# Tables of each engine's order in place of a scheduler, in a four-layer attention kernel on 8 cores

## The chip, the cores and the metric

The kernel runs on the 8 cores of one Trainium2 chip, as one program with different inputs on each core. The metric is the device time of the slowest core in microseconds. Before the change it is 318.7 us, the median of 3 runs (317.86 to 319.06).

## The reference

Four transformer layers of width 128 with 16 heads of 8 are applied in turn to `x` (2 samples of 512 tokens). Cut to what matters:

```python
# layer 0: gated self-attention, cross-attention on 77 context tokens, GELU MLP
x = x + gate_a * (softmax(q @ k.T * scale) @ v) @ W_proj        # 512 x 512 scores, 16 heads
x = x + cross_attn(ln(x), ctx);   x = x + gate_m * mlp(ln(x))
# layer 1: self-attention in windows of 64, cross-attention that keeps the 16 largest scores, SwiGLU MLP
top_s, top_i = lax.top_k(scores, 16);  attn = softmax(top_s)
# layer 2: masked self-attention with rotary positions, masked cross-attention, GELU MLP
# layer 3: cross-attention
```

Each layer norms its input, modulates it with a conditioning vector, and adds its results to `x`.

## The kernel before

Each core returns 128 of the 1024 token rows (4 cores share a sample). The first two layers are computed for all 512 tokens of the sample on every core, the last two for the core's own 128 alone, except that layer 2 needs keys and values of all 512.

The work is cut into seven attention stages: SELF0, CROSS0 (layer 0), WINDOW, TOPK16 (layer 1), SELF2, CROSS2 (layer 2), CROSS3 (layer 3). Through the first four, and up to the keys of SELF2, four streams `b` = 0 to 3 of 128 tokens run side by side; from SELF2 on there is one stream, so that every step needs the one before it. A piece is a tuple of a kind, a unit (stage, stream) and numbers. In the text `ex.s3b3.0` is the first `ex` of stage 3 (TOPK16), stream 3. The kinds that the text uses:

- `mx`: a score matmul of SELF0 (L1557) of which VectorE (DVE) takes the row maxima (L1359); `m`, `mT`: the maxima are split and turned, and a DMA puts them beside the queries.
- `tk`: scores of a block of heads (L1597 in the cross stages); DVE searches them (the minimum, L1366; in TOPK16 the sixteen largest, by MAX8 and MATCH_REPLACE8, L1378 to L1390 and L1186), and ScalarE (ACT) takes exponentials (L1104). `keep`: GpSimd (POOL) clears all but the sixteen (L921, L922). `tkend`: the last half of a search.
- `ex`: in SELF0 the scores again, with exponentials on ACT; in the others a turn of the probabilities on TensorE (L1444) and a copy to memory by ACT (L1007) or DVE (L1262).
- `pv`: probabilities times values; `save`, `oT`, `onT`, `proj`: the sums saved, turned, normed, turned, and projected.
- `ln`, `hT`, `q`, `k`, `v`: norm, turn, and projections of the next stage. `ha`, `hb`, `down`: the MLP (L1636, L1650). `ha` of layer 1 uses Silu, other exponentials use Exp, and ScalarE loads a table (L989) at each change.

TensorE, VectorE, ScalarE and GpSimd each run a list of pieces in order (`PE_ORDER`, `DVE_ORDER`, `ACT_ORDER`, `POOL_ORDER`), and wait on semaphores for what a piece needs. So a piece that waits holds all that stand behind it on its engine. The lists come from `program()`, a list scheduler that runs when the file is loaded: it holds one queue for each stream and engine in a fixed order, a cost for each step (`steps`), hops between engines (`HOP`), and picks the next piece by its earliest start and a rank (`RANK`, `KIND_RANK`, `HASTE`). One rule (`mate`, `MATED`) puts a second `tk` of the same stream right behind the first one.

The scheduler also gives each scored piece one of 6 PSUM banks (`BANK_OF`), and a number of columns of zeros (`FILL`). `keep_warm` (L1460) multiplies these zeros into the piece's bank just before the piece, 512 columns to a matmul, so that TensorE is busy where the plan has it wait. The plan's rule for them is

```python
fill[x] = 32 * max(0, min(FILL_MOST, int((start - free["T"]) * FILL_PART / FILLER)))
```

with `FILL_PART` 0.5 and `FILLER` 0.0135 us for 32 columns: half of the planned wait is filled.

Of the kernel before, what the change touches and what calls it, by code (L numbers as in the profile page):

```python
# [12 lines left out]

# [40 lines left out]


# [17 lines left out]

# [4 lines left out]

# [56 lines left out]

# [103 lines left out]
def post(s, b):  # L239
# [7 lines left out]
    if s == NSTAGE - 1:  # L247
# [17 lines left out]
ALONE = ("mod", "cn", "cnx", "cT", "ck", "cv", "kb", "gate")  # L265

AFTER = {"cT": ("cnx",), "ck": ("cT",), "cv": ("cT",), "cnx": ("cn",), "kb": ("ck",)}

NEEDS = {"ln": ("proj", "down"), "lnx": ("ln",), "hT": ("ln", "lnx"), "k": ("hT",), "ks": ("hT",), "q": ("hT",),
         "qs": ("hT",), "v": ("hT",), "stack": ("k", "ks", "q", "qs"), "kstack": ("stack",), "qstack": ("stack",),  # L270
         "m": ("mx",), "mT": ("m",), "save": ("pv",), "oT": ("save",), "onT": ("oT",), "proj": ("onT",), "ha": ("hT",), "hb": ("ha",),
         "down": ("ha", "hb")}


def steps(x):


    name, s = x[0], x[1][0] if x[0] not in ALONE else None
    n = TQ[s] if s is not None else 1
    if name in ("ln", "lnx", "hT", "k", "ks", "v") and s == SELF2:  # L280
        n = TH
    if name == "tk":
        turn, search, exps = {WINDOW: (0.62, 0.33, 0.79), TOPK16: (0.51, 2.3 if x[2] == 0 else 3.05, 0.83),
                              SELF2: (0.43, 0.6, 0.59), CROSS2: (0.64, 0.51, 0.83)}.get(s, (0.51, 0.51, 0.83))
        return [("T", turn), ("V", search), ("S", exps)]
    if name == "ex":
        return [("T", 0.22), ("S", 0.49)] if s == SELF0 else [("T", 0.22 if s == WINDOW else 0.44),
                                                              (item_reader(x), 0.48 if item_reader(x) == "S" else 0.61)]
    if name in ("q", "k") and s == WINDOW:
        return [("T", 0.86), (reader(x), 1.0 if reader(x) == "S" else 0.62)]  # L290
    if name == "ln":
        return [("V", 0.62 * n), ("P", 1.36 if norm_on_pool(s) else 0.55)]
    if name == "v":
        return [("T", 0.22 * n), ("V", 0.34 if s == WINDOW else 0.2 if s == SELF2 else 0.6)]
    if name == "pv":
        return [("T", {SELF2: 1.04, CROSS2: 0.41, CROSS3: 0.41}.get(s, 0.62))]
    return {"lnx": [("V", 0.3)], "hT": [("T", 0.11 * n), ("S", 0.34)],
            "q": [("T", 0.22), (reader(x), 0.25)], "k": [("T", 0.22), ("V", 0.21)],
            "ks": [("T", 0.22), ("V", 0.54)], "qs": [("T", 0.22), ("V", 0.54)],
            "stack": [("V", 1.06 if s and x[1][1] else 2.1)],  # L300
            "kstack": [("T", 0.65), (reader(x), 0.5)], "qstack": [("T", 0.65), (reader(x), 1.2)],
# [6 lines left out]
            "gate": [("T", 0.86), ("V", 0.6)]}[name]  # L308
# [14 lines left out]
def needs_of(stream):  # L323


    last, before, within = {}, {}, {}
    items = []
    for x in stream:
        name, u = x[0], x[1] if len(x) > 1 else None
        s, b = u if isinstance(u, tuple) else (None, None)  # L330
        before[x] = [last[n] for n in NEEDS.get(name, ()) if n in last]
        within[x] = []
        if name == "mx":
            before[x].append(("qstack", BOTH, x[2] // 2))
        if name in AFTER:
            before[x].append(AFTER[name])
        if name == "pv" and s == SELF0:
            before[x].append(("v", BOTH))
        if name == "tk" and s in CTX_OF:
            before[x] += [("kb", CTX_OF[s]), ("cv",)]  # L340
        if name == "hT" and u and s in (CROSS0, WINDOW) and not x[2] == (s == WINDOW):
            before[x].append(("mod", len(MOD_PIECES) - 1))
        if name == "onT" and s in (SELF0, WINDOW):
            before[x].append(("gate", NGB - 1))
        if name == "tk":
            before[x] += [last[n] for n in ("q", "k") if n in last]
            if x[2] >= PQ_SLOTS[b]:
                within[x].append(("S", ("ex", u) + item_range(s)[x[2] - PQ_SLOTS[b]], "T"))
        if name == "keep":
            after = ("tk", u, x[2] + 1) if x[2] < NBLOCKS[s] - 1 else ("tkend", u)  # L350
            within[x] += [("P", after, "V"), ("P", ("tk", u, x[2]), "S")]
        if name == "ex":
            if s == SELF0:
                before[x].append(last["mT"])
            elif s == TOPK16:
                before[x].append(("keep", u, block_of(x)))
            else:
                before[x].append(("tk", u, block_of(x)))
            items.append(x)
            if len(items) > RING[b]:  # L360
                within[x].append((item_reader(x), pv_of(items[-1 - RING[b]]), "T"))
        if name == "pv":
            before[x] += items_of(x)
        if name == "k" and s == SELF2:
            before[x] += [("pv", (SELF0, o), G - 1, T - 1) for o in range(NS)]
        if name == "tk" and s == SELF2:
            before[x] += [("qstack", (SELF2, 0), 1)] + [("kstack", (SELF2, o), 1) for o in range(NS)]
        last[name] = x
    return before, within


def program():

    streams = [[x for s in range(SELF2) for x in (prep(s, b) if s else []) + probabilities_of(s, b) + post(s, b)]
               + prep(SELF2, b) for b in range(NS)]
    streams += [list(ASIDE), list(STACKS)]
    streams[0] += [x for s in range(SELF2, NSTAGE) for x in (prep(s, 0) if s > SELF2 else [])
                                            + probabilities_of(s, 0) + post(s, 0)]  # L380
    before, within = {}, {}
    for stream in streams:
        for all_, own in zip((before, within), needs_of(stream)):
            all_.update(own)
    queues = {(b, e): [(x, k) for x in streams[b] for k, (engine, _) in enumerate(steps(x)) if engine == e]
              for b in range(len(streams)) for e in "TVSP"}
    progress = {x: n / len(stream) for stream in streams for n, x in enumerate(stream)}
    free = dict.fromkeys("TVSP", 0.0)
    order = {e: list(FIRST) for e in "TVSP"}
    events = {"P": [], "D": []}  # L390
    ended, whole, fill = {}, {}, dict(FIRST_FILL)
    banks = [[0.0, None] for _ in range(BANKS)]
# [1491 lines left out]
```

## Time and profile before

| | before |
|---|---|
| median of 3 runs | 318.7 us |
| the profiled execution: span of the slowest core | 317.3 us |
| spans of the 8 cores | 313.4 to 317.3 us |
| TensorE busy | 286.1 us (90%), 3034 matmuls |
| VectorE, ScalarE, GpSimd busy | 214.0, 201.0, 89.2 us |
| chain that ended last, by engine | PE 51%, DVE 25%, ACT 11%, POOL 6% |

The span of the profiled execution is 1.4 us below the median of the runs. TensorE's busy time has the zeros of L1460 in it. Times in the views are counted from the span's start; line numbers are those of the kernel before.

### The profile page before, as it was taken

Reading aid. Unit: us, or ns where it says so; the run is one execution under the profiler, and the core shown is the slowest. Engines: PE = TensorE matmul, PEld = TensorE weight load, DVE = VectorE, ACT = ScalarE, POOL = GpSimd, SP = SyncE. Lnnn points to the kernel's source line nnn. Section 1 sums busy time; section 2 is a strip of 40 time slices with the busy share of each in tenths; the row PEclk is TensorE's granted clock in tenths of the full one; section 3 lists DMA queues with packets and bytes.
Section 4 is the critical chain, followed back from the end, with each engine's and each line's share of the span. In section 5 each row is a group of like instructions: output and inputs, shape, how many; then the busy total and the mean of one; then the engine's idle time right before and its main releaser. Section 6 shows DMA issues by size and latency. Waiting matters only on the chain.

```text
span 317.3 us, 8312 instructions; the slowest of 8 cores (313.4 to 317.3 us)
## 1 busy us (share of the span) xinstructions
PE 286.1 (90%) x3034; PEld 188.7 (59%) x3034; DVE 214.0 (67%) x862; ACT 201.0 (63%) x554; POOL 89.2 (28%) x140
## 2 busy tenths in 40 slices
PE   8599989999999979999999999598889999878776
PEld 3258546555666657777666766265569767534432
DVE  5846989589870246456789895979969979433231
ACT  5370575868689867977958964367735266526353
POOL 5000046520230054007274461666641100000110
PEclk9976899999999999999999999879999999999999
DMA  6799000000000000000000000000000000000000
GB/s 154 247 311 342 10 2 3 3 3 2 1 5 4 2 0 2 3 2 2 3 2 2 4 0 3 0 3 1 2 0 3 2 0 2 4 0 0 2 1 8
DMA packets 3032, 9.05 MB, mean 29 GB/s; under 512 B 739, under 2 KB 1968, under 8 KB 2608
## 3 DMA queue, kind: packets, MB, share of 16 engines
q1 hardware_dynamic: 2760, 8.48, 8.7%
q8 instruction: 24, 0.39, 0.5%
q14 instruction: 16, 0.13, 0.1%
q10 hardware_dynamic: 232, 0.05, 0.1%
HBM read 8.41 MB, written 0.07 MB: 27 GB/s over the span
## 4 chain that ended last, share of the span: by engine, by line
PE 51%; DVE 25%; ACT 11%; POOL 6%; issue 5%; DMA 1%; DVEq 0%; ACTq 0%; POOLq 0%
PE bank L1444 12%; DVE mmax L1359 4%; PE outputs L1741 4%; PE bank L1688 3%; PE bank L1557 3%; PE bank L1496 3%; PE bank L1597 3%; PE bank L1636 3%; PE bank L1460 3%; ACT PQ_others L1104 2%; DVE left L1384 2%; ACT L989 2%; POOL xhat L910 2%; POOL rstd L905 2%; PE bank L1582 2%
## 5 line engine op out<-in xcount | busy, mean ns | idle before, releaser
L1460 PE MATMUL bank<-spread_out 128*128 128x512 bf16 (+11 forms) x214 | 53.6, 328 | 3.9 <-ACT PQ_others L1104 1.4
L905 POOL TENSOR_TENSOR rstd<-veps,half_neg 128x1 f32<-128x1 f32 x27 | 15.1, 560 | 137.1 <-DVE veps L1172 137.0
L1359 DVE TENSOR_REDUCE mmax<-bank 128x1 f32<-128x512 f32 x64 | 40.9, 682 | 10.8 <-PE bank L1557 10.6
L1005 ACT ACTIVATE PT<-bank 128x512 f32<-128x512 f32 x64 | 34.8, 601 | 8.8 <-PE bank L1688 8.6
L1104 ACT ACTIVATE PQ_others<-bank,shift 128x77 f32<-128x77 f32 (+1 forms) x144 | 33.4, 335 | 8.1 <-DVE shift L1387 5.5
L1104 ACT ACTIVATE PQ<-bank,shift 128x77 f32<-128x77 f32 (+2 forms) x96 | 29.4, 407 | 10.6 <-DVE shift L1366 9.3
L1366 DVE TENSOR_REDUCE shift<-bank 128x4 f32<-128x308 f32 (+2 forms) x56 | 27.1, 515 | 10.7 <-PE bank L1597 8.5
L1460 PEld LDWEIGHTS bank<-spread_out 128*128 128x128 bf16 x214 | 20.5, 103 | 21.6 <-issue 3.2
L1262 DVE COPY PT<-bank 77x512 f32<-77x512 f32 (+2 forms) x32 | 21.7, 681 | 12.6 <-PE bank L1444 11.9
L1007 ACT ACTIVATE PT<-bank 77x512 f32<-77x512 f32 (+2 forms) x40 | 23.2, 596 | 5.3 <-PE bank L1444 4.8
L1444 PE MATMUL bank<-ident,PQ_others 128*77 128x128 f32 (+1 forms) x144 | 22.0, 279 | 3.0 <-POOL PQ_others L922 2.4
L1395 DVE RECIPROCAL rsum<-bank 128x16 f32<-128x16 f32 x19 | 4.8, 252 | 29.4 <-PE bank L1444 29.4
L921 POOL TENSOR_SCALAR left<-left 128x308 f32<-128x308 f32 x16 | 15.7, 979 | 30.8 <-DVE left L1186 24.6
L1061 ACT ACTIVATE hT<-bank,M 128x128 f32<-128x128 f32 x23 | 10.4, 463 | 20.7 <-PE bank L1444 20.6
L1444 PE MATMUL bank<-ident,PQ 128*128 128x128 f32 (+2 forms) x144 | 22.0, 278 | 1.4 <-ACT PQ L1104 1.4
L1444 PE MATMUL bank<-ident,xhat 128*128 128x128 f32 x50 | 14.8, 313 | 7.7 <-DVE xhat L1215 3.0
L1688 PE MATMUL bank<-QS,KS 99*128 99x256 bf16 x128 | 20.7, 274 | 0.2 <-DVE mmax L1359 0.2
L1557 PE MATMUL bank<-KS,QS 96*128 96x512 bf16 x64 | 20.8, 389 | 0.0
L1444 PEld LDWEIGHTS bank<-ident,PQ 128*128 128x128 f32 (+2 forms) x144 | 16.3, 141 | 7.4 <-ACT PQ L1104 2.6
L1444 PEld LDWEIGHTS bank<-ident,PQ_others 128*77 128x77 f32 (+1 forms) x144 | 15.5, 136 | 7.1 <-POOL PQ_others L922 2.9
L1741 PE MATMUL outputs<-PT,V 128*9 128x128 f32 x512 | 19.4, 274 | 0.1
L1404 DVE TENSOR_TENSOR X<-bank,X 128x128 f32<-128x128 f32 x28 | 7.9, 286 | 15.8 <-PE bank L1650 8.3
(163 smaller groups left out, 598.7 us busy)
## 6 DMA issues: line engine op xcount, KB each, us to landing
W<-in_w SPq DMA_DIRECT2D x1, 1920.0 KB, 26.2
ada_then_heads<-in_ada SPq DMA_DIRECT2D x1, 1664.0 KB, 10.3
Wg<-in_raw SPq DMA_DIRECT2D x1, 1088.0 KB, 19.0
rows<-in_row SPq DMA_DIRECT2D x1, 896.0 KB, 16.5
context_then_hidden<-in_wc SPq DMA_DIRECT2D x1, 512.0 KB, 13.4
rope<-in_rope SPq DMA_DIRECT2D x1, 512.0 KB, 20.2
vrows<-in_vrow SPq DMA_DIRECT2D x1, 448.0 KB, 12.1
W<-in_w SPq DMA_DIRECT2D x1, 384.0 KB, 19.8
```

The lines of the kernel that those rows point to most:

```text
L905: pool.tensor_tensor(rstd[:, b, 0:n], veps[:, b, 0:n], half_neg[:, 0:n], ALU.pow)\
L1005: act.activation(to, frm, ACT.Exp, scale=SCALE).then_inc(ready_by_scalar.sem, 1)
L1007: act.activation(to, frm, ACT.Copy).then_inc(ready_by_scalar.sem, 1)
L1104: ins = act.activation(unturned(b, n)[:, k], src[:, k], ACT.Exp, bias=shift[:, b, n % slots, i:i + 1], scale=1.0 if s == TOPK16 else -1.0)
L1262: dve.tensor_copy(turned(x)[0:keys], bank(x)[0:keys, :])\
L1359: dve.tensor_reduce(mmax[:, b, t, h:h + 1], src[:, :], AX, ALU.max).then_inc(empty, 1)
L1366: dve.tensor_reduce(shift[:, b, n % PQ_SLOTS[b], 0:CB[s]], src[:, 0:CB[s] * KEYS[s]].rearrange("p (i k) -> p i k", i=CB[s]), AX, ALU.min)\
L1444: return pe.matmul(to, frm, eye[0:n, 0:n], start=True, stop=True, is_transpose=True)
L1460: pe.matmul(to[:, 0:n], operands[:, 0:P], operands[:, 0:n], start=True, stop=True)
L1557: ins = pe.matmul(to[:, :], QS[0:QK_ROWS, h, at:at + P], KS[0:QK_ROWS, h // 2, :], start=True, stop=True)
L1688: ins = pe.matmul(to[:, at].rearrange("p (h q) -> p h q", h=2), KS[0:ROWS, h // 2, kt * P:(kt + 1) * P], QS[0:ROWS, h:h + 2, b * SH:(b + 1 ...
L1741: ins = pe.matmul(dst, V1[:, kt, v], p[:, 0:n], start=kt == 0, stop=kt == T - 1)
```

## The change

`program()`, its costs, its needs and its ranks are taken out. In their place stand tables: for each engine a string of letters, one letter for each piece, that names the queue from which the next piece comes; digits for the banks; and digits (base 36) for the zeros, in steps of 128 columns. The pieces themselves, the waits and the instructions of each piece stay as they were.

```diff
-def program():
...
-(PE_ORDER, DVE_ORDER, ACT_ORDER, POOL_ORDER, SP_ORDER), BANK_OF, FILL = program()
...
+def kind_of(x):
+
+    return {"mx": 1, "m": 1, "mT": 1, "tk": 2, "keep": 2, "tkend": 2, "ex": 3, "pv": 3, "save": 3}.get(x[0], 0)
+
+
+def queues():
+
+    streams = [[x for s in range(SELF2) for x in (prep(s, b) if s else []) + probabilities_of(s, b) + post(s, b)]
+               + prep(SELF2, b) for b in range(NS)]
+    streams[0] += [x for s in range(SELF2, NSTAGE) for x in (prep(s, 0) if s > SELF2 else [])
+                   + probabilities_of(s, 0) + post(s, 0)]
+    return [[x for x in streams[b] if kind_of(x) == k] for k in range(4) for b in range(NS)] + [ASIDE, STACKS]
+
+
+def order_of(engine, turns):
+
+    own = [iter([x for x in queue if engine in engines_of(x)]) for queue in queues()]
+    return FIRST + [next(own["abcdefghijklmnopqr".index(letter)]) for letter in "".join(turns)]
+
+
+def banks_of(pieces, digits):
+
+    last, out = {}, {}
+    for x, digit in zip(pieces, "".join(digits)):
+        out[x] = int(digit), last.get(digit)
+        last[digit] = x
+    return out
...
+TAKEN = [
+    ("qrrfegerggrrereereqeegqgqrgghrgerqremregrergeemqomqqooemoeemmmgfggmemqgmgommmffgmmfmmmfmfogofmmm"
...
+BANK_DIGITS = [
+    "012345012345012450124510324510245031254310523410532104251324015324013524015402315402314503214503"
...
+FILL_DIGITS = [
+    "000000000000000000000000000000000000000000000000000000000000000000000000000000000000000000000001",
+    "000000000000000000000000000000000000000000000000000000000000000000000000000000000000000000000000",
+    "000032031000000040000000000000000001100000000000000000000000000010020000000c00000000550000300020",
+    "0000000000000000010000001000000000000000k7000000000f00000000006305000000000100000000000002700017",
+    "000000090000000000000000000000000000000786l75000f330886l7em76000f330785",
+]
+
+PE_ORDER, DVE_ORDER, ACT_ORDER, POOL_ORDER = [order_of(engine, turns) for engine, turns in zip("TVSP", TAKEN)]
+SP_ORDER = [x for x in ACT_ORDER if x[0] == "mT"] + [("out", (CROSS3, 0))]
+BANKED = [x for x in PE_ORDER if x[0] == "ex" or x[0] not in NO_BANK]
+BANK_OF = banks_of(BANKED, BANK_DIGITS)
+FILL = {x: FILL_STEP * int(digit, 36) for x, digit in zip(BANKED[-len("".join(FILL_DIGITS)):], "".join(FILL_DIGITS))}
```

Where before one queue for each stream held its maxima, searches, sums and the rest in one fixed order, each of the four kinds now has a queue of its own, so that the kinds of one stream can pass each other. Read out, the tables hold the same pieces as the lists before. On TensorE a piece moves by 4.4 places of 531 on average, on DVE by 2.3 of 312, on ACT by 2.1 of 302; the order of the stages and of the output turns is the same. The table of POOL lacks two pieces for which POOL had nothing to do.

Columns of zeros, without the 10,752 ahead of the first pieces, which stay as they are:

| pieces of TensorE | before | after |
|---|---|---|
| from the 9th to the norm of the third WINDOW stream (about 25 to 160 us) | 14,880 | 3,968 |
| from there to the last keys of SELF2 (160 to 255.6 us) | 35,104 | 11,648 |
| SELF2, CROSS2, CROSS3 (255.6 us to the end) | 29,280 | 28,672 |

Three places that the text speaks of, as read from the lists (zeros in brackets):

```text
TensorE between the first score and the first turn of stream 3 in TOPK16
before: tk.s3b3.0  tk.s3b3.1  onT.s3b2  onT.s2b1  proj.s3b0  proj.s3b2  proj.s2b1  [5120] ex.s3b3.0
after:  tk.s3b3.0  onT.s2b1  hT.s3b0.1  onT.s3b2  tk.s3b3.1  tk.s3b3.2  proj.s2b1  proj.s3b2
        ha.s3b0.0  [2560] hT.s3b1.0  [896] q.s3b1  tk.s3b3.3  ex.s3b3.0
TensorE and DVE in CROSS2 and CROSS3
before: tk.0  tk.1  tk.2  [1728] ex.0  tk.3  ex.1 ...     DVE: tk.0  tk.1  tk.2  ex.0  tk.3 ...
after:  tk.0  tk.1  tk.2  tk.3  [1920] ex.0  ex.1 ...     DVE: tk.0  tk.1  tk.2  tk.3  ex.0 ...
ScalarE's Silu in TOPK16
before: Silu: ha.s3b2 ha.s3b0 -> Exp ... Silu: ha.s3b3 ha.s3b1 -> Exp            (11 table loads in all)
after:  Silu: ha.s3b0 -> Exp ... Silu: ha.s3b2 -> Exp ... Silu: ha.s3b3 ha.s3b1 -> Exp      (13 in all)
```

The values `v` of SELF0 also move from the 21st to the 9th piece of TensorE, and on DVE ahead of the first maxima.

## Rows read from the trace of the kernel before

**Rows 1.** Page, part 1: engine, busy us (share of the span), instructions.

```profile
PE 286.1 (90%) x3034; PEld 188.7 (59%) x3034; DVE 214.0 (67%) x862; ACT 201.0 (63%) x554; POOL 89.2 (28%) x140
```

**Rows 2.** Page, part 4: the chain that ended last, its shares by engine.

```profile
PE 51%; DVE 25%; ACT 11%; POOL 6%; issue 5%; DMA 1%; DVEq 0%; ACTq 0%; POOLq 0%
```

**Rows 3.** Windows: length, busy us of PE, PEld, DVE, ACT, POOL; clock, DMA.

```profile
25.00:160.00 135.00, 129.44 (x1562) 86.80 (x1561) 89.65 (x268) 98.49 (x276) 37.40 (x62) 0.97 0.06 21
160.00:255.60 95.60, 85.65 (x942) 61.80 (x940) 81.61 (x495) 56.54 (x176) 44.71 (x61) 0.96 0.01 2
255.60:317.30 61.70, 50.73 (x454) 30.02 (x454) 27.21 (x59) 31.90 (x78) 2.55 (x5) 0.99 0.01 2
```

**Rows 4.** The same windows for L1460 (zeros) alone: PE and PEld busy.

```profile
25.00:160.00 135.00, 12.26 (x50) 4.84 (x50) 0.97 0.06 21
160.00:255.60 95.60, 24.91 (x94) 8.93 (x94) 0.96 0.01 2
255.60:317.30 61.70, 16.48 (x70) 6.70 (x70) 0.99 0.01 2
```

**Rows 5.** Timeline of PE around the longest wait: start, us, what, idle before.

```profile
196.60 2.32 PE L1460 MATMUL bank<-spread_out 128*128 128x512 bf16 x10
201.33 0.66 PE L1444 MATMUL bank<-ident,PQ_others 128*77 128x128 f32 x4 [2.41 <-POOL PQ_others L922]
```

**Rows 6.** Pieces of the chain of waits, 190 to 222 us: start, us, what.

```profile
191.86 0.26 PE bank L1444
193.24 0.42 PE bank L1544 x2
194.72 0.77 PE bank L1597 x4
...
206.71 1.33 PE bank L1597 x4
208.04 2.01 PE bank L1636 x8
...
211.64 1.28 ACT L989
```

**Rows 7.** A piece of the same chain at 116 us.

```profile
116.58 0.91 PE bank L1636 x8
```

**Rows 8.** Windows around the fall of the clock, columns as in rows 3.

```profile
190.00:204.00 14.00, 10.50 (x147) 6.45 (x145) 10.17 (x65) 5.82 (x19) 5.11 (x8) 1.00 0.01 2
204.00:210.80 6.80, 6.69 (x23) 3.93 (x23) 5.12 (x42) 2.66 (x9) 5.32 (x9) 0.50 0.01 2
210.80:217.00 6.20, 5.40 (x41) 4.43 (x40) 6.10 (x53) 6.14 (x18) 3.62 (x4) 1.00 0.01 3
```

**Rows 9.** Timeline of ACT in CROSS2.

```profile
284.32 2.70 ACT L1104 ACTIVATE PQ<-bank,shift 128x77 f32<-128x77 f32 x12 [1.49 <-DVE shift L1366]
287.38 0.98 ACT L1104 ACTIVATE PQ<-bank,shift 128x77 f32<-128x77 f32 x4 [0.35 <-DVE shift L1366]
```

**Rows 10.** Timeline of DVE in CROSS2.

```profile
286.12 0.69 DVE L1262 COPY PT<-bank 77x512 f32<-77x512 f32 x1 [1.12 <-PE bank L1444]
286.80 0.48 DVE L1366 TENSOR_REDUCE shift<-bank 128x4 f32<-128x308 f32 x1
```

**Rows 11.** Groups by line: the table loads of ACT, busy us, mean ns.

```profile
L989 ACT ACT_TABLE_LOAD x11 | 14.1, 1283 | 0.2
L989 ACT ACTIVATE unread<-cols 128x1 f32<-128x1 f32 x11 | 2.2, 203 | 0.1
```

**Rows 12.** Page, part 6, and the timeline of SP: when the value biases land.

```profile
vrows<-in_vrow SPq DMA_DIRECT2D x1, 448.0 KB, 12.1
...
3.65 0.43 SPq L843 DMA_DIRECT2D vrows<-in_vrow  x1
```

**Rows 13.** Windows of 60 to 160 us for L1460 alone, and of all.

```profile
60.00:160.00 100.00, 9.87 (x42) 4.08 (x42) 1.00 0.01 2
...
60.00:160.00 100.00, 95.78 (x1281) 65.85 (x1280) 61.36 (x200) 79.71 (x238) 23.28 (x39) 1.00 0.01 2
```

More of the change, by code:

```diff
@@ L264 @@
     + [("gate", i) for i in range(NGB)]
[L265 to L301, printed above, removed]
[6 rows of a table removed]
-            "gate": [("T", 0.86), ("V", 0.6)]}[name]
 def norm_on_pool(s):
@@ L320, in table_of @@
     return ACT.Exp if x[0] == "tk" or (x[0] == "ex" and x[1][0] == SELF0) else None
[L323 to L369, printed above, removed]
@@ L529, with bias_row, engines_of @@
 PQ_SLOTS = [4] + [3] * (NS - 1)
-(PE_ORDER, DVE_ORDER, ACT_ORDER, POOL_ORDER, SP_ORDER), BANK_OF, FILL = program()
+def bias_row(u, which):
+    s = u[0]
+    i = GATE_OF.get((s, which))
+    if i is None:
+        return "cp0" if s == CROSS0 else "p3"
+    return i if i in BIASED else None
+def engines_of(x):
+    name = x[0]
+    if name in ("pv",):
+        return "T"
+    if name in ("keep", "kb"):
+        return "P"
+    if name == "save":
+        return "S"
+    if name == "ln":
+        return "VP"
+    if name == "cn":
+        return "VP"
+    if name in ("lnx", "cnx", "stack", "m", "tkend"):
+        return "V"
+    if name == "tk":
+        return "TVS"
+    if name == "ex":
+        return "T" + item_reader(x)
+    if name == "out":
+        return ""
+    gates_or_bias = name == "gate" or name == "onT" and bias_row(x[1], 0) is not None \
+        or name == "ha" and x[2] == 0 and bias_row(x[1], 1) is not None
+    return "T" + reader(x) + "P" * gates_or_bias
@@ new lines @@
+FILL_STEP = 128
+TAKEN = [
+    ("qrrfegerggrrereereqeegqgqrgghrgerqremregrergeemqomqqooemoeemmmgfggmemqgmgommmffgmmfmmmfmfogofmmm"
+     "hhmogmoohaofhaffoaooonohohhafooaoooiiiihhhoofmmcfmfcmpcfnfnmmhnpppannhncnfpaphcnapnkkkknhphnnnnn"
+     "hooppnphnnnnoonppnnppappoobppcbpcpbpacppbdbcdacjjjjdacaannnciidniinnmammdmllllmmbcappacbppbappkk"
+     "kdcadkdaboioodoiidoobdccbdcidmmdclllcdkkkpbplpbbppmmmpjkjjoomndbjdaodnnnoaoadnnodbclbacllbcabblp"
+     "jjpcccjcapjpppnadnnddnnnabaabaadbacdcdcbcabbdaabaddddcbbbbcddbbiiiiimimmmiiiimimmmmimiiiimmmmmmm"
+     "mmmaaaaaiiiimmmmmmmmaaaaaaaaiiiimmmmmmmmaaa"),
+    ("qegeggefeeeeeggqqqqeghqggqgeeeeegqqeeeegggfqggfgffffgghfhfahfaahfhhfhhiiihhfimcffffccafhhhaakkhk"
+     "hkhhoobcbbccdaadjjdjccjanniiniimamlllblapppaabkkbdkckddiooiddcicbcdilllbidkplkpkjjjkdkjaddbnnnaa"
+     "bclbcblcljjlcljajjdccaacnaddbaaaababacdcccbddabdbadbdddbbbbdcbiiiiiimimiiimimmmiiiiimmmaaaaiiiim"
+     "mmaaaaaaaiiiimaa"),
+    ("rrrrrrrrrerrmrrgroqmmoomommemmmmmmmmommgmooofaooonoaooaoohiioiimcmmpnnmpnppcnnafpcnpnkknnnnkpkhn"
+     "npnnppnoopopppbcapppbabdccajjjajniidicmidmnlmlllacbpcpkkdakaobkodidobicdmidmcilcllpbkplbbmkpmkjj"
+     "jomnkdojaoodnodbaclbblapcjlclpjjpppjdnnnnabdcdbbdaabdcbiiiimmiiiiiiimiiimiimmmmaaaiiiimmaaaaaiii"
+     "immmma"),
+    ("qqqqqqdqaabccaacbccbaadaccdabddidbidcbiickkkkddaabblclajclljbjjcadbdbdbaaaaa"),
+]
@@ new lines @@
+FILL_DIGITS = [
[4 more added lines that the diff above has]
+    "000000090000000000000000000000000000000786l75000f330886l7em76000f330785",
+]
@@ L546, in last_item @@
     return [x for x in ITEMS if x[1] == u][-1]
-def bias_row(u, which):
-    s = u[0]
-    i = GATE_OF.get((s, which))
-    if i is None:
-        return "cp0" if s == CROSS0 else "p3"
-    return i if i in BIASED else None
 class Count:
```

126 lines of the change are left out of this document (8 added, 118 removed), and 6 rows, old and new, of the table n.

## Prediction

> **What bounds the kernel now.** I read the page's busy times first, then the chain of waits, then windows by stage with and without the zeros, and last the timeline at the longest wait.
>
> TensorE is busy 286.1 of 317.3 us, DVE 214.0, ACT 201.0 [rows 1], and TensorE carries 51% of the chain that ended last, DVE 25% [rows 2]. But part of TensorE's busy time is zeros, which are there because the plan has it wait. So I take the zeros out. In each window: length, less busy time, plus the zeros' busy time, is the time in which TensorE did no work.
>
> - 25 to 160 us (SELF0, CROSS0, most of WINDOW): 135.0 - 129.44 + 12.26 = 17.8 us, of which 12.26 are zeros and 5.6 are idle [rows 3, 4].
> - 160 to 255.6 us (rest of WINDOW, TOPK16 with its MLP, keys of SELF2): 95.6 - 85.65 + 24.91 = 34.9 us, 24.91 zeros and 9.9 idle [rows 3, 4].
> - 255.6 us to the end (one stream): 61.7 - 50.73 + 16.48 = 27.5 us, nearly all of it the latency of a serial chain [rows 3, 4].
>
> So in the first two stretches, where four streams could cover each other, 52.7 us of 230.6 are waits of TensorE. Is another engine full there? From 25 to 160 us none is: DVE is busy 89.65 of 135, ACT 98.49. From 160 us DVE is busy 81.61 of 95.6 us; it can give 14.0 us at most, unless its searches move ahead of 160 us, and the tables keep the stages' order [rows 3]. The limit is thus the order in which pieces stand, with DVE a few per cent behind it in the second stretch.
>
> **The change part by part.** No instruction of a piece changes. What changes is the order, the banks, the zeros, and two table loads. I price these one by one.
>
> Zeros as a statement of the plan. Before, zeros fill half of the planned wait of a piece. In the last stretch, where the order hardly changes, the tables have 28,672 columns for 29,280, so the scale of the zeros is about the same, and their number can be read as the plan's waits. In the first stretch they fall from 14,880 to 3,968, by 73%; in the second from 35,104 to 11,648, by 67%. That is the plan's view, not the chip's, and it gives only the upper ends: 0.73 x 12.26 = 9.0 us in the first stretch and 0.67 x 24.91 = 16.7 us in the second, where DVE's 14.0 us is the lower cap [rows 3, 4]. The lower end of both is nothing: if the operands of the pieces that move up come no earlier than before, TensorE waits for the same things at other places.
>
> One wait done by hand. The longest is ahead of ex.s3b3.0: ten matmuls of zeros from 196.60 us and then 2.41 us of idle time, until POOL has cleared all but sixteen, at 201.33 us; 4.7 us in all [rows 5]. The new order puts into that place two more tk, an ha, a q and two hT, and takes one proj out. By the chain's pieces these are 0.77 us for two tk, 0.91 for an ha, 0.42 for a q and twice 0.26 for the turns, 2.6 us; less some 0.3 for the proj (estimated from the q, which is also two matmuls) it is 2.3 us, half of 4.7 [rows 6, 7]. The other half is DVE's search and POOL's clearing, which no order of TensorE shortens.
>
> What follows that wait is dearer than it looks. From 204.0 to 210.8 us the granted clock is 0.50 (1.2 GHz instead of 2.4), with TensorE busy 6.69 of 6.80 us [rows 8]. Four matmuls of tk take 1.33 us there for 0.77, and eight of ha 2.01 for 0.91 [rows 6, 7]. So half of the 6.8 us, about 3.4 us, is a price of the wait before it, and these pieces stand on the chain. If the wait is half as long, this may go too.
>
> I take half of the upper end in both stretches, as in the one wait that I filled: 4.5 us in the first (between 0 and 9.0) and 7.0 us in the second (half of 14.0, between 0 and 14.0). The clock's 3.4 us are inside the 7.0, not beside it.
>
> The last stretch. In CROSS2 DVE first copies ex.0 (0.69 us), then searches tk.3 (0.48), and ACT idles 0.35 us for that search [rows 9, 10]; CROSS3 has the same pattern, so there are two. In the new order the search stands ahead of the copy and TensorE scores tk.3 without waiting for ex.0, so ACT goes on at once: 0.35 twice, 0.7 us. In SELF2 the scores run further ahead of the turns; I add 0.3 us for it, which is about one more such wait. Sum 1.0 us (0 to 2). Cover: the copy of ex.0 is now 0.48 us later, but its sum waits for the output bank only, and ACT's last exponentials end later than both. If that is wrong, the 0.48 us come back twice, and the term is nothing.
>
> The rule that pairs two tk goes. Nothing is lost with it: two tk in a row take 0.77 us at the full clock, no less than two alone would at half of that each [rows 6]. Priced at 0.
>
> Two more table loads. Each is 1.28 us and the first use 0.20 us [rows 11], so ACT gets 3.0 us more, between 195 and 217 us. Behind a load stand exponentials of the searches, and behind these POOL and TensorE. ACT is busy 5.82 of 14.0 us and 2.66 of 6.8 there, 6.14 of 6.2 only after 210.8 us, where the present loads stand on the chain [rows 6, 8]. Split in two the Silu work blocks ACT for shorter times, but once more. I take 0 (between -1.3, if the block on the chain shrinks by one load, and +3.0).
>
> Values of SELF0 earlier. On DVE their addition now stands ahead of all maxima, and waits for a DMA that is issued at 3.65 us and lands 12.1 us later, at 15.8 us [rows 12]. The first maxima can't start earlier than about then, so nothing is held. The matmuls only change places in a stretch that has no gaps. Priced at 0 (to +0.7, the addition itself).
>
> New banks: six as before, dealt in another turn; a bank that comes back too soon is a wait of TensorE, and lies within the ends above. POOL, SP and the DMAs: the same work in nearly the same order, 0.
>
> Sum: 317.3 - 4.5 - 7.0 - 1.0 = 304.8 us of span. The median of the runs is 1.4 us above the span of the profiled execution, so 306.2 us.
>
> **The rivals.** (a) The plan holds on the chip as well: 9.0, 14.0 and 2.0 us go, 317.3 - 25.0 + 1.4 = 293.7 us. For it: no engine but DVE is near full, and each wait that goes takes zeros with it which sometimes outlast the wait. Against it: 15.5 us of the waits in the first two stretches are idle time beside the zeros, so the plan misses about three in ten [rows 3, 4]; and a denser order has fewer places to hide what it misses.
>
> (b) The waits only move. The searches of TOPK16 and POOL's clearing form a chain through four streams, and SELF2 starts when the last stream is done. Then only the last stretch and a part of the first are gained, some 3 us: 317.3 - 3 + 1.4 = 315.7 us, with anything from 312 to 320 for such cases. For it: DVE carries 25% of the chain [rows 2], and the tables still hold zeros ahead of those pieces. Against it: TensorE did 60.7 us of work in 95.6 us there, so DVE is late mostly because its scores come late [rows 3, 4].
>
> (c) Slower: the clock. With a third of the zeros left in the second stretch, TensorE is idle where it was busy, and runs at 1.2 GHz for longer than the 6.8 us of now. Place: 160 to 255.6 us. Price: its work there is 60.7 of 95.6 us, so each microsecond at the low clock holds 0.64 us of work that takes twice as long as it would. The gain of 12.5 us is eaten up once such stretches are 20 us longer than now. With 28 us more it is 0.64 x 28 = 17.9 us against 12.5: 318.7 + 5.4 = 324 us. For it: the one long wait of now did bring the clock down, zeros and all [rows 5, 8]. Against it: from 60 to 160 us the zeros are only 9.87 of 95.78 us of busy time, and the clock is 1.00 throughout [rows 13].
>
> A rule that bears on this is in the Trainium skill, "TensorE: Matmul & The Clock Gate", Part 1, under "What's actually happening": the throttled state is the default, and activity is what releases it. It speaks against taking zeros out. The trace agrees with the direction (0.50 after the longest wait), and by the rule alone the time would be that of (c).
>
> **How the numbers follow.** The forecast (some half of the plan's waits, 299 to 312 us) gets 0.57; (a) (293 to 299) 0.13; (b) (312 to 320) 0.20; (c) 0.10. The predicted time is 306.2 us. The range that leaves out 2 in 10 is 294 to 318 us: it has the forecast, (a) nearly whole and most of (b). A measurement of this kernel tells about 0.5% from no change, 1.6 us. Faster by more (under 317.1 us): 0.57 + 0.13 + 0.12 of (b) = 0.82. Within it: 0.08 of (b) = 0.08. Slower: (c), 0.10.
>
> **What would show it.** In the profile after: the time without work in windows of the same pieces should fall from 17.8 to about 13 us and from 34.9 to about 28 us, and the last stretch from 61.7 to about 60.7 us. SELF2's first scores should come at about 244 us, for 255.6. The stretch at clock 0.50 near 204 us should be gone or shorter, the idle time of 0.35 us ahead of ACT's last exponentials in CROSS2 gone, and two more L989 rows should stand off the chain. The forecast is wrong if DVE's idle time in TOPK16 stays as it is (then b), or if the clock in a window of 160 us and later is well below 0.96 (then c).

## The result, and the profile after

The new kernel takes 302.1 us (median of 4 runs, 300.1 to 302.5) where the old one takes 318.8: a ratio of 0.947, 95% interval 0.944 to 0.950. The forecast was 306.2 us. In some executions one die has a lower clock and is over 1% longer than the other; where a kernel's runs include such ones, the times given here and below are medians of the others. The profiled execution has a span of 300.3 us on its slowest core, 1.8 us below the median.

The page of the new kernel, parts 1, 2 (the granted clock in tenths, 40 slices) and 4 (the chain's shares); it answers to [rows 1, 2]:

```profile
PE 270.8 (90%) x2929; PEld 186.6 (62%) x2929; DVE 212.8 (71%) x862; ACT 200.5 (67%) x558; POOL 89.6 (30%) x140
...
PEclk9998799999999997885999899959999999999999
...
PE 61%; DVE 21%; ACT 9%; issue 4%; POOL 2%; DMA 1%; ACTq 0%; POOLq 0%; DVEq 0%
```

DVE, ACT and POOL are busy as long as before; TensorE is busy 15.3 us less, and yet its share of the chain rises from 51 to 61%. Over the whole span the kernel moved towards TensorE.

The same three stretches, cut at the same pieces (the turned norm of the third WINDOW stream, hT of stream 3, and SELF2's first scores); columns as in [rows 3]. New kernel, all instructions:

```profile
25.00:151.00 126.00, 123.30 (x1514) 88.13 (x1513) 86.92 (x272) 95.63 (x275) 37.67 (x62) 0.91 0.07 25
151.00:239.70 88.70, 77.87 (x889) 59.80 (x889) 81.41 (x489) 59.03 (x181) 44.82 (x61) 0.94 0.01 2
239.70:300.30 60.60, 49.40 (x446) 28.59 (x446) 27.07 (x59) 31.35 (x78) 2.56 (x5) 1.00 0.01 3
```

And for the zeros alone (now L1322), which answers to [rows 4]:

```profile
25.00:151.00 126.00, 3.79 (x13) 1.51 (x13) 0.91 0.07 25
151.00:239.70 88.70, 8.40 (x34) 3.33 (x34) 0.94 0.01 2
239.70:300.30 60.60, 15.59 (x62) 6.00 (x62) 1.00 0.01 3
```

| stretch | length | TensorE busy | idle | DVE's free time |
|---|---|---|---|---|
| first | 135.0 to 126.0 (-9.0) | 129.4 to 123.3 (-6.1) | 5.6 to 2.7 (-2.9) | 45.4 to 39.1 |
| second | 95.6 to 88.7 (-6.9) | 85.7 to 77.9 (-7.8) | 9.9 to 10.8 (+0.9) | 14.0 to 7.3 |
| last | 61.7 to 60.6 (-1.1) | 50.7 to 49.4 (-1.3) | 11.0 to 11.2 (+0.2) | 34.5 to 33.5 |

The three changes sum to the 17.0 us between the spans. Three readings:

- In the second stretch TensorE is as idle as before. What went is busy time, 7.8 us of it; the zeros fell by more than that, from 24.9 to 8.4 us.
- The work left after the zeros are taken off did not stay the same: 60.7 us before, 69.5 after, for the same pieces. A matmul of zeros overlaps its neighbours (at 78.34 us of the old trace one lasts 0.21 us, and the next matmul starts 0.04 us after it), so its busy time taken off whole takes off some of theirs too; more time at the low clock adds to the work as well. My 34.9 us "without work" was too large by such overlaps.
- The clock is lower, 0.91 for 0.97 in the first stretch and 0.94 for 0.96 in the second. These are the slowest cores; over all eight it is 0.91 to 0.98 from 60 to 151 us (before, 1.00 to 160 us) and 0.88 to 0.94 from there to 239.7 us (before, 0.95 to 0.96 to 255.6 us).

Where it is lower, same columns, new kernel:

```profile
116.00:123.00 7.00, 7.00 (x64) 4.97 (x60) 1.57 (x4) 3.64 (x15) 0.00 (x0) 0.51 0.01 2
133.00:143.40 10.40, 10.40 (x56) 7.21 (x54) 6.34 (x31) 6.53 (x25) 3.61 (x6) 0.51 0.01 2
...
164.00:167.30 3.30, 3.30 (x17) 3.22 (x17) 2.94 (x25) 2.23 (x9) 2.50 (x4) 0.50 0.00 0
...
194.60:201.50 6.90, 4.60 (x19) 3.99 (x20) 6.80 (x56) 6.28 (x18) 3.38 (x6) 0.51 0.00 1
```

The old kernel had 1.00 from 60 to 160 us and one such stretch of 6.8 us at 204 [rows 8, 13]. The new one has four, and in three of them TensorE is busy all the time. Right before the first fall, from 100 to 116 us, it is busy 15.29 of 16.00 us at the full clock, and before the second 9.83 of 10.00 us:

```profile
100.00:116.00 16.00, 15.29 (x187) 12.35 (x189) 9.64 (x32) 14.19 (x49) 9.34 (x16) 1.00 0.00 1
123.00:133.00 10.00, 9.83 (x202) 8.41 (x201) 6.99 (x19) 8.18 (x32) 0.93 (x2) 1.00 0.01 2
```

The cores differ in it, and in time (view by core, new kernel: span, mean granted clock):

```profile
core 0: 300.3 us, clock 0.943
core 1: 295.3 us, clock 0.960
...
core 3: 293.9 us, clock 0.965
...
core 7: 297.8 us, clock 0.937
```

Twice (1 - clock) times the span is a core's time at 1.2 GHz, 21 to 38 us. A line through the eight cores rises by 0.27 us of span for a microsecond of it; in the other three executions of the new kernel it is 0.35 to 0.43.

The place of the former longest wait, timeline of TensorE, new kernel; it answers to [rows 5]:

```profile
187.79 1.25 PE L1322 MATMUL bank<-spread_out 128*128 128x512 bf16 x5
190.13 0.33 PE L1306 MATMUL bank<-ident,xhat 128*128 128x128 f32 x1 [1.09 <-POOL xhat L772]
190.30 0.54 PE L1322 MATMUL bank<-spread_out 128*128 128x512 bf16 x2
...
192.14 0.66 PE L1306 MATMUL bank<-ident,PQ_others 128*77 128x128 f32 x4
...
195.74 1.11 PE L1306 MATMUL bank<-ident,PQ_others 128*77 128x128 f32 x4 [2.14 <-POOL PQ_others L784]
```

ex.s3b3.0 (192.14) no longer waits. But 1.25 us of zeros and 1.09 us of idle time now stand ahead of hT.s3b1.0 (190.13), 0.54 us of zeros ahead of the q behind it, and ex.s3b3.1 (195.74) waits 2.14 us for POOL. Together 5.0 us, where the one wait was 4.7. Not all of this is new, as the hT and the q had waits and zeros of their own before (timeline of TensorE, old kernel; the clock is 0.50 from 204 us):

```profile
202.65 0.27 PE L1460 MATMUL bank<-spread_out 128*128 128x224 bf16 x1
204.11 0.48 PE L1444 MATMUL bank<-ident,xhat 128*128 128x128 f32 x1 [1.20 <-POOL xhat L910]
204.38 0.98 PE L1460 MATMUL bank<-spread_out 128*128 128x512 bf16 x2
```

Counted over the same four pieces (ex.s3b3.0, ex.s3b3.1, hT.s3b1.0 and its q), zeros and idle time were 4.73 + 0.27 + 1.20 + 0.98 = 7.2 us and are 5.0 now. What the new kernel is held by there is DVE. From 185 to 204 us its chain of waits is DVE's searches almost without a break: four lines of them (L1240, L1246, L1048, L1252) have 83% of it, where the old chain went through TensorE, DVE, POOL and ScalarE in turn [rows 6]. Some of its pieces:

```profile
193.59 0.86 DVE left L1246 x4
...
194.70 0.50 DVE top L1252 x4
195.21 0.59 DVE top L1240 x4
...
195.82 0.95 DVE left L1246 x5
```

ScalarE in CROSS2, new kernel, which answers to [rows 9]: the sixteen exponentials run in one go, and the 0.35 us ahead of the last four is gone.

```profile
268.15 3.56 ACT L966 ACTIVATE PQ<-bank,shift 128x77 f32<-128x77 f32 x16 [1.49 <-DVE shift L1228]
```

The table loads (L851 now; 13 of 1283 ns) in the chain of waits of the new kernel:

```profile
107.72 0.82 ACT L851
...
271.74 0.81 ACT L851
```

Between 195 and 240 us none is on the chain. Before, the loads at 211.64, 215.22 and 226.22 us were.

### The profile page after: what moved, and what is told of

The parts are those of the page before. It is cut to its first block, busy times and chain, and to the rows that moved or that the text cites. A ratio compares the mean times of both kernels' runs of the same rounds, so it can differ in the third digit from the quotient of the medians.

```text
span 300.3 us, 8142 instructions; the slowest of 8 cores (293.9 to 300.3 us)
## 1 busy us (share of the span) xinstructions
PE 270.8 (90%) x2929; PEld 186.6 (62%) x2929; DVE 212.8 (71%) x862; ACT 200.5 (67%) x558; POOL 89.6 (30%) x140
## 4 chain that ended last, share of the span: by engine, by line
PE 61%; DVE 21%; ACT 9%; issue 4%; POOL 2%; DMA 1%; ACTq 0%; POOLq 0%; DVEq 0%
PE bank L1306 14%; PE outputs L1603 5%; PE bank L1419 5%; PE bank L1550 5%; PE bank L1358 4%; DVE left L1246 4%; DVE left L1048 3%; PE outputs L1618 3%; DVE top L1240 2%; PE bank L1498 2%; DVE top L1252 2%; PE bank L1366 2%; PE bank L1459 2%; PE bank L1444 2%; PE bank L1399 2%
## 5 line engine op out<-in xcount | busy, mean ns | idle before, releaser
L966 ACT ACTIVATE PQ_others<-bank,shift 128x77 f32<-128x77 f32 (+1 forms) x144 | 33.5, 353 | 6.0 <-DVE shift L1249 4.3
L966 ACT ACTIVATE PQ<-bank,shift 128x77 f32<-128x77 f32 (+2 forms) x96 | 28.4, 415 | 7.8 <-DVE shift L1228 6.2
L1322 PE MATMUL bank<-spread_out 128*128 128x512 bf16 (+3 forms) x109 | 27.8, 339 | 0.1
L1306 PE MATMUL bank<-ident,PQ_others 128*77 128x128 f32 (+1 forms) x144 | 23.2, 299 | 2.4 <-POOL PQ_others L784 2.1
L1306 PE MATMUL bank<-ident,PQ 128*128 128x128 f32 (+2 forms) x144 | 22.4, 294 | 1.3 <-ACT PQ L966 1.1
L1419 PE MATMUL bank<-KS,QS 96*128 96x512 bf16 x64 | 21.9, 396 | 0.1
L1306 PEld LDWEIGHTS bank<-ident,PQ_others 128*77 128x77 f32 (+1 forms) x144 | 17.1, 146 | 7.3 <-ACT OG L977 2.6
L1306 PE MATMUL bank<-ident,xhat 128*128 128x128 f32 x50 | 14.9, 319 | 7.4 <-DVE xhat L1077 2.9
L1306 PEld LDWEIGHTS bank<-ident,PQ 128*128 128x128 f32 (+2 forms) x144 | 16.7, 147 | 7.8 <-ACT PQ L966 4.7
L1603 PE MATMUL outputs<-PT,V 128*9 128x128 f32 x512 | 18.5, 273 | 0.0
L1306 PEld LDWEIGHTS bank<-ident,xhat 128*128 128x128 f32 x50 | 6.9, 146 | 16.6 <-DVE xhat L1258 5.1
```

Source lines behind the costliest of these rows:

```text
L966: ins = act.activation(unturned(b, n)[:, k], src[:, k], ACT.Exp, bias=shift[:, b, n % slots, i:i + 1], scale=1.0 if s == TOPK16 else -1.0)
L1306: return pe.matmul(to, frm, eye[0:n, 0:n], start=True, stop=True, is_transpose=True)
L1322: pe.matmul(to[:, 0:n], operands[:, 0:P], operands[:, 0:n], start=True, stop=True)
L1419: ins = pe.matmul(to[:, :], QS[0:QK_ROWS, h, at:at + P], KS[0:QK_ROWS, h // 2, :], start=True, stop=True)
L1603: ins = pe.matmul(dst, V1[:, kt, v], p[:, 0:n], start=kt == 0, stop=kt == T - 1)
```

## The experiments

Each kernel holds both schemes, the scheduler's lists (OLD) and the tables' (NEW), and picks by a few lines; the diffs are against the choice `ORDERS, BANK, FILL = NEW, NEW_BANK, NEW_FILL`, which is the new kernel. "First matmul of a piece" below is its start on TensorE, the median over the cores whose trace can be read out piece by piece (6 of 8).

My theory was: the order takes waits away, the zeros are only their trace in the plan. Its rivals: the zeros themselves were in the way, whatever the order; and the clock.

**Order and zeros apart.** The new order with the old zeros:

```diff
-ORDERS, BANK, FILL = NEW, NEW_BANK, NEW_FILL
+ORDERS, BANK, FILL = NEW, NEW_BANK, OLD_FILL
```

> The new order and banks with the zeros of the kernel before, piece by piece (79,264 columns for 44,288). Theory O (the order made the gain, the zeros only hold the clock): within 3 us of the new kernel, 299 to 305 us, with the granted clock back at about 0.97, since the zeros lie in waits or are paid back by the clock. Rival Z (the zeros stood in the way, and their removal made the gain): the 35,000 columns at 0.42 ns are 14.6 us, so 310 to 317 us.

Measured: 316.5 us, from a single run (all four: 314.4 to 334.6). Nearly the whole gain is gone; the time is where rival Z had it. Windows of its slowest core, all and then the zeros alone (L1579 there):

```profile
25.00:148.40 123.40, 120.66 (x1560) 87.16 (x1558) 89.16 (x274) 97.17 (x277) 37.73 (x62) 0.97 0.04 13
148.40:253.50 105.10, 96.28 (x948) 71.29 (x945) 82.32 (x489) 60.16 (x180) 44.71 (x61) 0.85 0.01 2
...
25.00:148.40 123.40, 12.74 (x51) 5.25 (x51) 0.97 0.04 13
148.40:253.50 105.10, 27.06 (x94) 9.63 (x93) 0.85 0.01 2
```

In the first stretch the old zeros cost little: the third WINDOW norm comes at 148.9 us (median of cores) for 146.6 in the new kernel and 157.9 in the old, so 9 of 11.3 us stay. In the second they cost 13.3 us by the median of the cores and 16.4 on the slowest (105.1 for 88.7), with 18.7 us more of zeros: the waits that they filled are not there any more, so they stand on the path. As to the clock, over the eight cores it is 0.96 to 1.00 from 60 to 148.4 us (0.91 to 0.98 in the new kernel to 151), and 0.85 to 0.94 behind (0.88 to 0.94): the old zeros do not hold it in the second stretch, with 27.06 us of them on the slowest core.

The old order with the new zeros:

```diff
-ORDERS, BANK, FILL = NEW, NEW_BANK, NEW_FILL
+ORDERS, BANK, FILL = OLD, OLD_BANK, NEW_FILL
```

> The order and banks of before with the zeros of the new tables, piece by piece. Theory O: 316 to 321 us, no gain, since TensorE waits for the same operands; a lower clock makes it slower if anything. Rival Z: 304 to 309 us, most of the gain without a change of order.

Measured: 325.6 us (323.8 to 326.0), ratio 1.021 (1.016 to 1.026), slower than before and above what either theory gave, so Z by itself is out too. Windows of core 0:

```profile
25.00:157.40 132.40, 122.79 (x1513) 81.38 (x1513) 88.80 (x266) 98.50 (x276) 37.87 (x63) 0.99 0.04 12
157.40:258.00 100.60, 83.50 (x880) 61.96 (x881) 81.80 (x494) 56.32 (x175) 44.19 (x60) 0.86 0.01 2
171.00:177.80 6.80, 6.80 (x56) 5.07 (x54) 4.16 (x17) 5.34 (x22) 2.65 (x3) 0.50 0.01 2
198.30:208.50 10.20, 6.46 (x19) 2.99 (x19) 8.49 (x62) 2.90 (x11) 6.95 (x10) 0.50 0.00 0
```

Here the waits are real. TensorE is idle 17.1 us in the second stretch (100.60 - 83.50) for 9.9 before [rows 3], and the clock falls at 171 us, where it did not before. So alone the order gives -2.3 us, within its scatter, and the zeros +6.8; both together give -16.6. My reading is that zeros cost where the waits in the order are shorter than they are, and pay where the waits are real. It has one gap: the tables' zeros were placed for another order, and the old order with none at all was not run.

The new order with no zeros at all between the 9th scored piece and SELF2:

```diff
 ORDERS, BANK, FILL = NEW, NEW_BANK, dict(NEW_FILL)
+for x in NEW_BANKED[8:NEW_BANKED.index(("tk", (SELF2, 0), 0))]:
+    FILL[x] = 0
```

> The new kernel without any zeros from the 9th scored piece to SELF2 (15,616 columns less); SELF2 and later keep theirs. If the tables' zeros lie in waits and hold the clock: 303 to 309 us and more time at 0.50 between 150 and 240 us. If even these stand in the way, up to 6.6 us less: 296 to 301 us. If they do neither: 302 us.

Measured: 301.4 us (301.4 to 302.6), ratio 0.948 (0.944 to 0.953), the same as the new kernel. Windows of core 0:

```profile
145.50:236.60 91.10, 78.63 (x859) 63.16 (x859) 82.01 (x491) 59.06 (x181) 44.78 (x61) 0.85 0.01 2
185.60:202.70 17.10, 14.00 (x48) 10.05 (x49) 16.38 (x132) 14.09 (x41) 10.43 (x15) 0.50 0.00 1
```

The clock is lower (0.83 to 0.91 over the cores in the second stretch), with 17.1 us in one piece at 0.50, but in those DVE is busy 16.38 us: it is mostly DVE that sets the pace there, and TensorE at half its clock has the time. The tables' own zeros in the first two stretches are worth nothing that shows, and without any the new order keeps its whole gain. Whether they do nothing, or cost as much as they give back by the clock, this run does not tell.

**The two parts of the order.** The new lists, banks and zeros up to the 246th piece of TensorE (the end of CROSS0's MLP of stream 0), the old ones from there:

```diff
+CUTS = 246, 117, 132, 42
+FIRST_PART = set(NEW[0][:CUTS[0]])
+ORDERS = mixed(*CUTS)        # new[:n] + old[n:] for each engine
```

> The new order, banks and zeros up to the MLP of the first CROSS0 stream (246 pieces of TensorE, to about 104 us in the new kernel and 115 us in the kernel before), then those of before. If the gains of the parts are independent, the 10.9 us that the new kernel is ahead at that point stay: 307 to 309 us. If the rest can't use the head start (its later waits are set by the searches, or by the clock), less stays: 312 to 318 us.

Measured: 313.6 us, ratio 0.984 (0.981 to 0.988), so 5.2 us are gained. It is 8.7 us ahead at the 246th piece, 7.1 at the third WINDOW norm, 5.4 at TOPK16's last stream and at the end. And the reverse, old up to there and new behind it:

```diff
+ORDERS = [old[:n] + new[n:] for new, old, n in zip(NEW, OLD, CUTS)]
```

> The reverse of the first hybrid: the order, banks and zeros of before up to the MLP of the first CROSS0 stream (246 pieces of TensorE), the new ones from there on. If the gains of the two parts add up (5.1 us were measured for the first part alone, of 16.6): 307 to 308.5 us. If the second part's order can only use a head start that the first gives it: 311 to 316 us. If the second part makes the gain by itself: 303 to 305 us.

Measured: 314.5 us, ratio 0.984 (0.978 to 0.989), 4.2 us gained. Alone the parts give 5.2 and 4.2, together 16.6: about 7 us come only with both. The old second half lets go of a part of the head start (8.7 us to 5.4), perhaps since its zeros have a fixed length, so that what comes earlier waits; what the seam between two orders costs by itself was not separated from that. My terms, one for each stretch, took them as independent.

**Four tk in a row.** The prediction priced the end of the pairing rule at nothing. But the new order does more than drop it: in CROSS0, CROSS2 and CROSS3 all four tk of a stream stand together. The timeline of TensorE, old kernel (two tk, a turn, two tk):

```profile
74.73 0.66 PE L1444 MATMUL bank<-ident,PQ 128*77 128x128 f32 x4
75.32 0.79 PE L1597 MATMUL bank<-KCB,QC 32*128 32x308 f32 x4
76.04 0.66 PE L1444 MATMUL bank<-ident,PQ 128*77 128x128 f32 x4
```

and the new one (four tk, eight matmuls):

```profile
68.34 0.80 PE L1459 MATMUL bank<-KCB,QC 32*128 32x308 f32 x8
```

Eight take as long as four. Each tk uses 32 of the 128 rows of the array, its own 32. The Trainium skill, "TensorE: Matmul & The Clock Gate", Part 3, "Packing small matmuls - row/col tiling", says that matmuls on different 32-row groups run at the same time; the trace agrees, with 0.80 us for four groups and 0.79 for two. To price it, one matmul of 32 columns of zeros ahead of tk.2 in those six rows, and in the twin ahead of tk.0:

```diff
+for stream in (CROSS0, 0), (CROSS0, 1), (CROSS0, 2), (CROSS0, 3), (CROSS2, 0), (CROSS3, 0):
+    x = ("tk", stream, 2)
+    FILL[x] = FILL.get(x, 0) + 32
```

> The new kernel with one matmul of 32 columns of zeros ahead of tk.2 in CROSS0 (four streams), CROSS2 and CROSS3, six places; nothing else differs. In the old trace two tk of CROSS0 in a row (four matmuls) take 0.79 to 0.98 us, in the new one four tk in a row (eight matmuls) 0.80 to 1.03 us. Theory R (a row of four tk costs TensorE no more than a row of two, and that is a part of the gain): each of the six rows becomes two rows, some 0.8 us more each, 4 us on a TensorE that is full in CROSS0: 305 to 307 us, and L1459's busy time rises from 14.6 to about 18 us. Theory N (the rows only look short, the time goes with the order of the searches and the exponentials alone): 302 to 303 us, as its twin with the zeros ahead of tk.0.

> The twin: the same six matmuls of 32 columns of zeros, ahead of tk.0 in place of tk.2, so that the four tk still follow each other. Both theories: 302 to 303 us (six short matmuls, each about 0.1 us, and in CROSS2 and CROSS3 in time that TensorE waits anyway). The difference between this run and the other one is the price of breaking the rows, without that of the zeros.

Measured: 304.0 us (302.1 to 304.0) with the rows broken, 300.0 us (299.5 to 301.8) with the twin; ratios to the old kernel 0.953 (0.950 to 0.956) and 0.943 (0.940 to 0.946). The price of breaking the rows is 4.0 us. Both times lie below their ranges, as the twin came at 300.0 us and not at 302; the difference is the one that R gave. The busy time of these matmuls is 18.7 us, for 14.6 in the new kernel. Timeline of TensorE with the rows broken:

```profile
68.98 0.79 PE L1719 MATMUL bank<-KCB,QC 32*128 32x308 f32 x4
69.82 0.79 PE L1719 MATMUL bank<-KCB,QC 32*128 32x308 f32 x4
```

By first matmuls the broken kernel is 1.7 us behind the twin at the 246th piece, where two of CROSS0's four rows are done, and 3.4 at the third WINDOW norm, where all are. Theory R held; the rows of CROSS0 are on a full TensorE.

**The new kernel again, and zeros against the low clock.** To know the scatter between sessions, the new kernel unchanged:

> The new kernel with nothing changed, beside the next one on the same chip: both theories 300 to 303 us. It tells how much of the difference between 300.0 us (zeros ahead of tk.0) and 302.1 us (new) is the scatter between two sessions.

Measured: 300.5 us (two runs, 299.4 and 301.7), ratio 0.946 (0.941 to 0.950). So 300.0 us for the twin is the new kernel's own time, and differences of 2 us between sessions say nothing. The falls of the clock in the first stretch belong to this scatter: here five of the eight cores have 1.00 from 60 to 150 us.

Three attempts to hold the clock with zeros. First 512 columns ahead of every fourth scored piece from the 237th to the 346th of TensorE, where the new falls are:

```diff
 ORDERS, BANK, FILL = NEW, NEW_BANK, dict(NEW_FILL)
+for x in banked(NEW[0][236:346])[::4]:
+    FILL[x] = max(S, FILL.get(x, 0))        # S is 512
```

> The new kernel with 512 columns of zeros ahead of every fourth scored piece between the 236th and the 346th of TensorE (25 places, 12,160 columns more), where its clock falls to 1.2 GHz without TensorE being idle. If the low clock costs more there than the zeros: the stretches at 0.50 between 115 and 150 us go, 296 to 301 us. If the zeros are only more work on a full TensorE: 5.1 us more, 305 to 308 us, or the clock falls all the same.

Measured: 306.8 us (306.2 to 309.4), ratio 0.966 (0.959 to 0.972): some 5 us worse than the new kernel. On a full TensorE zeros are only more work. From 60 to 154 us five of the eight cores have a clock of 1.00 and the others 0.95 to 0.96, no more than the unchanged kernel above has without them. Then zeros in the waits that are left near 190 us:

```diff
+FILL.update({("hT", (TOPK16, 1), 0): 5120, ("ex", (TOPK16, 3), 1, 0, 0): 4608, ("hT", (TOPK16, 2), 1): 1024})
```

> The new kernel with 8,192 columns of zeros more at the three waits of TensorE that its trace still shows around 190 us: ahead of the turn for stream 1 (2,560 more, 1.1 us idle), ahead of the second turn of stream 3 (4,608, 2.1 us idle) and ahead of the MLP's turn of stream 2 (1,024, 0.5 us idle). If zeros in real waits hold the clock: the stretch at 0.50 near 194 us goes or shrinks, 298 to 301 us. If the clock falls all the same (as it did in the kernel before, with 5,120 columns there): 302 to 303 us.

Measured: 302.2 us (299.0 to 303.2), ratio 0.948 (0.944 to 0.953), no change. All eight cores have a clock of 0.94 from 151 to 239.7 us, for 0.88 to 0.94 in the new kernel, and nothing came of it. Last, both the latter zeros and the twin's:

> The new kernel with the short zeros ahead of the four tk and the long zeros in the two or three waits that are left near 190 us, together. If each of them lifts the clock for longer than it takes time, 298 to 300 us, under the new kernel by more than the scatter; if both differences were scatter, 300 to 303 us as the new kernel.

Measured: 301.6 us (300.6 to 303.1), ratio 0.951 (0.948 to 0.954), beside 300.5 for the unchanged kernel on the same chip: no gain. No version tried beats the new kernel by more than the scatter.

Not tried: the new banks against banks dealt in plain rotation, the Silu pieces put back together, and the order between streams apart from the order within them. Each needs an order worked out anew, in which no engines wait for each other in a circle; what these parts are worth stays open.

## Why the prediction was right, and where it was not

**The total.** 306.2 us forecast, 302.1 measured, inside 294 to 318. The likeliest case, some half of the plan's waits, was to give 299 to 312 us, and did. (b) is out: SELF2's first scores came at 239.7 us, earlier than the 244 of the forecast. (a) gave 293.7 us; the total is nearer to the forecast. The time without work fell further than I said: 126.00 - 123.30 + 3.79 = 6.5 us in the first stretch, for about 13, and 88.70 - 77.87 + 8.40 = 19.2 us in the second, for about 28, though this measure takes off too much where there are many zeros.

**First stretch: the direction right, the term mis-sized.** 4.5 us (0 to 9.0) was forecast; the profiled execution gained 9.0, the upper end, and the median of the cores 11.3. The failed step is "I take half of the upper end in both stretches, as in the one wait that I filled": one wait of TOPK16 was carried over to a stretch with other limits. Shown: some 3 us of it (3.4 by first matmuls) are the rows of four tk in CROSS0, which I had priced at 0 under "The rule that pairs two tk goes". That step asked only whether a pair is lost, and from [rows 6] read a price for two, not what four in a row cost. And not half, but nearly all of the plan's waits went. Between the same two pieces (38.8 to 107.4 us, now 38.9 to 99.4), all instructions and then the zeros, old kernel and new:

```profile
38.80:107.40 68.60, 66.45 (x847) 40.36 (x845) 47.44 (x111) 53.08 (x130) 19.29 (x32) 1.00 0.01 3
38.80:107.40 68.60, 4.64 (x19) 1.76 (x19) 1.00 0.01 3
...
38.90:99.40 60.50, 60.09 (x846) 40.77 (x845) 45.00 (x108) 50.47 (x129) 19.31 (x32) 1.00 0.01 3
38.90:99.40 60.50, 0.22 (x1) 0.10 (x1) 1.00 0.01 3
```

Zeros and idle time fall from 6.8 us to 0.6, 6.2 of the 8.1 us that this part gained, and TensorE is then full. Why the new order leaves no waits has a reason that is argued and not tested: "none is" full holds for the average over 135 us, and not for parts of it. Windows, columns as in [rows 3], of the old kernel:

```profile
60.00:85.00 25.00, 24.68 (x306) 14.41 (x306) 20.93 (x51) 17.41 (x47) 3.31 (x6) 1.00 0.01 2
85.00:107.00 22.00, 21.45 (x326) 14.11 (x326) 8.33 (x24) 20.13 (x51) 2.94 (x6) 1.00 0.01 4
```

and of the new one:

```profile
60.00:80.00 20.00, 19.91 (x258) 12.98 (x260) 17.03 (x47) 17.88 (x48) 4.04 (x7) 1.00 0.01 3
80.00:100.00 20.00, 19.76 (x333) 14.19 (x326) 9.97 (x27) 18.63 (x51) 1.79 (x3) 1.00 0.02 4
```

DVE was busy 84% of the first part and ACT 92% of the second, with ACT at 70% in the first. After, ACT has 89 and 93%: with queues of their own, exponentials stand beside the searches in both.

**Second stretch: the size right, the place of the wait done by hand wrong.** 7.0 us forecast, 6.9 measured (5.6 by the median of the cores). DVE's free time, the cap, went from 14.0 to 7.3 us, so half of it was used, as forecast. But the wait that I filled was to shrink from 4.7 to 2.4 us. It went altogether, and others stand at the pieces around it: 7.2 us over the four pieces became 5.0, which is 2.2 less, near the 2.3 that I took, but the hT that I put into the gap brought a wait for POOL of its own, which the step left out. The idle time did not fall (+0.9); the zeros did (-16.5 us of busy time, some of it overlap). And the low clock at 204 us, whose 3.4 us were inside the term, is not gone but is at 194.6 us. The cap is what the trace bears out, with the chain on DVE's searches from 185 to 204 us; that just half of it was used was carried over from one wait, and is luck as much as insight.

**Zeros as a statement of the plan.** "Their number can be read as the plan's waits" held for the order that they were planned for: the old order with the tables' zeros in place of its own costs 6.8 us, the new order with the old zeros some 14. In the first stretch the 73% came in full. That the upper ends are no plain sum is shown by the two halves of the order: 5.2 and 4.2 us alone, 16.6 together.

**Last stretch.** 1.0 us forecast, 1.1 measured, and ACT's 0.35 us gone as said.

**Table loads, values of SELF0, POOL and the DMAs: 0.** Held as far as the trace shows it. The two added loads are off the chain, and so are the three that were on it between 195 and 240 us; the first keys of SELF0 (its eighth kstack) come at 38.9 us for 38.8. What the loads cost by themselves was not measured.

**Rival (c), the clock.** More time at 1.2 GHz came, without the loss. From 110 to 240 us the slowest core has 27.2 us at 1.2 GHz, for 6.8 before: 20.4 us more, the very point from which (c) was to eat up the gain (on the median core 20.5 us for 10.2). Two of its steps failed. The place: two of the four falls, 17.4 of the 27.2 us, came not where TensorE had become idle, but where it was busy 7.00 of 7.00 and 10.40 of 10.40 us. The price: 0.64 us for a microsecond was to be 13 us; by the lines through the cores, 0.27 to 0.43, it is some 5.5 to 9 us, an estimate. Where DVE sets the pace the low clock costs little, as far as one run shows it (the kernel without zeros: 17.1 us at 0.50, and the same time). The Trainium skill, "TensorE: Matmul & The Clock Gate", Part 1, "What's actually happening", has the clock follow how busy the engine was. The old order without its own zeros agrees (idle 17.1 us for 9.9, 0.86 for 0.96); the stretches at 116 and 133 us, entered from 15.29 of 16.00 and 9.83 of 10.00 us of busy time, don't show it, and there the measurement decides.

## What to carry to other kernels

Fillers belong to the order for which they were computed. Here the new order with the old fillers lost nearly the whole gain, the old order with the new ones became slower, and the new order with none up to SELF2 kept it all; so a new order is to be timed with its fillers recomputed, and with none. Look for a full engine in short windows, as an average over 135 us hid a pair of stretches in which DVE (84%) and then ScalarE (92%) were nearly full. Small matmuls on different 32-row groups are free beside each other only while nothing, not even one short matmul over all 128 rows, stands between them.

## What was not expected of the hardware

The granted clock fell to 0.50 with TensorE busy throughout (7.00 of 7.00 us and 10.40 of 10.40), on turns, sums and window scores of 8 rows (L1306, L1618, L1444), and it fell at other places on other cores of the same run (time at 1.2 GHz 21 to 38 us, spans 293.9 to 300.3 us). Why it fell there stays open. More zeros are no sure hold on it: in the second stretch of the new order it is 0.85 to 0.94 over the cores with the old zeros, 0.88 to 0.94 with the tables' and 0.83 to 0.91 with none. And a matmul of 32 columns between two pairs of tk costs not its own time but that of a second pass, 0.8 us.
